# Loading ScalarE's table with logarithm and exponential together, behind the experts of a decoder

## The diff under test

```diff
             act.wait_ge(sem("w_split_dve"), 6)
             nc.scalar.copy(wqb[:, :, 0].rearrange("p c h n -> p c (h n)"), wab[:].rearrange("p c h n -> p c (h n)")).then_inc(sem("wab_moved"), 1)
-            preload(ACT.Ln)
+            nc.scalar.preload_act_table_set("natural_log_exp_and_others")
```

## The program it belongs to

```python
def _layernorm(x, axis=-1, eps=1e-05):
    m = jnp.mean(x, axis=axis, keepdims=True)
    v = jnp.var(x, axis=axis, keepdims=True)
    return (x - m) / jnp.sqrt(v + eps)
...
    x = x + _L0_attn_ref(_layernorm(x, axis=-1), ...)   # Fourier attention
    x = x + _L0_xattn_ref(_layernorm(x, axis=-1), ...)  # long convolution
    x = x + _L0_ffn_ref(_layernorm(x, axis=-1), ...)    # 8 experts, 2 a row, GELU
    x = x + _L1_attn_ref(_layernorm(x, axis=-1), ...)   # latent attention, rotary, softmax
    x = x + _L1_xattn_ref(_layernorm(x, axis=-1), ...)  # int8 cross attention, softmax
    x = x + _L1_ffn_ref(_layernorm(x, axis=-1), ...)    # ternary network, SiLU
```

## Baseline

| what | value |
|---|---|
| median of 3 runs | 777.13 us (776.04 to 778.58) |
| span of the profiled execution, first to last instruction | 774.9 us |
| TensorE (PE) busy | 590.2 us, 76% |
| VectorE (DVE) busy | 459.4 us, 59% |
| ScalarE (ACT) busy | 319.3 us, 41% |
| GpSimd (POOL) busy | 257.2 us, 33% |
| mean granted TensorE clock | 0.887 of full speed |
| granted clock from 388 to 427 us | 0.78 |

### Profiler output for the unedited kernel

The page is one execution under the profiler, slowest core; times in us unless marked ns, Lnnn a source line. Parts: engine busy times, 40 slices in busy tenths (PEclk is TensorE's granted clock), DMA queues, the critical chain, the costliest instruction groups (busy, mean ns, idle before and its releaser), DMA issues.

```text
span 774.9 us, 12670 instructions
## 1 busy us (share of the span) xinstructions
PE 590.2 (76%) x4241; PEld 425.4 (55%) x4242; DVE 459.4 (59%) x998; ACT 319.3 (41%) x747; POOL 257.2 (33%) x300
## 2 busy tenths in 40 slices
PE   3857896447499999999356989899889677763674
PEld 3446343434288888898223656576575265542332
DVE  3677999672544555455254453535365736767686
ACT  1511200423333333333254654717473535555454
POOL 4930687656000000000366863909423300000000
PEclk9969999555699999999878999999999889895698
DMA  7694202455401101110242000000001300000000
GB/s 273 222 369 154 87 0 66 152 173 207 156 29 54 54 27 54 54 55 19 62 129 65 1 0 2 1 1 0 1 1 47 117 1 3 2 2 1 0 27 27
DMA packets 34251, 52.17 MB, mean 67 GB/s; under 512 B 3097, under 2 KB 24161, under 8 KB 33825
## 3 DMA queue, kind: packets, MB, share of 16 engines
q1 hardware_dynamic: 31680, 43.49, 16.9%
q0 software_dynamic: 2528, 8.13, 2.9%
HBM read 40.60 MB, written 11.01 MB: 67 GB/s over the span
## 4 chain that ended last, share of the span: by engine, by line
PE 52%; DVE 16%; POOL 12%; ACT 11%; issue 4%; DMA 3%; another core or an unknown queue 0%; SPq 0%; ACTq 0%; DVEq 0%
PE bank L1536 16%; PE bank L1549 5%; PE bank L1685 4%; POOL sm L509 3%; POOL rq L502 3%; POOL qs L504 2%; POOL rq L500 2%; PE bank L1415 2%; ACT pT L805 2%; PE bank L1444 2%; PE bank L1446 2%; PE bank L1445 2%; DMA wraw<-in_L_ffn_W 1%; PE bank L1845 1%; PE bank L1946 1%
## 5 line engine op out<-in xcount | busy, mean ns | idle before, releaser
L659 ACT ACTIVATE hf<-bank,be 128x256 f32<-128x256 f32 x120 | 50.4, 471 | 79.4 <-PE bank L1536 73.1
L1536 PE MATMUL bank<-h,wsp 128*128 128x256 f16 x720 | 81.3, 273 | 2.2 <-DVE h L1090 1.5
L490 POOL DMA_INDIRECT yg<-expert_rows,pos x16 | 15.5, 970 | 192.5 <-DMA expert_rows<-yb 188.0
L1536 PEld LDWEIGHTS bank<-h,wsp 128*128 x720 | 69.6, 98 | 12.1 <-issue 3.9
L1088 DVE CAST h<-hf 128x512 f16<-128x512 f32 x60 | 25.6, 427 | 65.8 <-ACT hf L659 64.3
L704 ACT ACTIVATE sm<-sm,nm 128x128 f32<-128x128 f32 x128 | 49.8, 394 | 1.0 <-DVE nm L1201 1.0
L472 POOL TENSOR_TENSOR kvp<-xnT,cxT 128x512 f32<-128x512 f32 x32 | 35.7, 1137 | 42.3 <-ACT xnT L563 32.4
L569 ACT CAST wsp<-wraw 128x2048 f16<-128x2048 f32 x12 | 22.6, 1900 | 63.5 <-DMA wraw<-in_L_ffn_W 63.5
L449 POOL TENSOR_TENSOR wsp<-wraw,wsp 128x512 f16<-128x512 f32 x40 | 45.8, 1178 | 8.7 <-ACT wsp L569 8.4
L1198 DVE SCALAR_TENSOR_TENSOR sm<-bank,const 128x512 f32<-128x512 f32 x32 | 22.1, 691 | 38.5 <-PE bank L1652 38.5
L1536 PE MATMUL bank<-xgT,wsp 128*128 128x256 f16 x360 | 44.2, 282 | 0.1
(11 more groups left out here) (295 smaller groups left out, 1342.7 us busy)
## 6 DMA issues: line engine op xcount, KB each, us to landing
wraw<-in_L_ffn_W SPq DMA_DIRECT2D x16, 512.0 KB
wraw<-in_L_ffn_W SPq DMA_DIRECT2D x8, 1024.0 KB
sorted_rows<-early POOLq DMA_DIRECT2D x2, 1920.0 KB, 16.6
xg<-sorted_rows SPq DMA_DIRECT2D x15, 256.0 KB, 2.8
expert_rows<-yb SPq DMA_DIRECT2D x15, 256.0 KB, 2.2
cxT<-in_ctxT SPq DMA_DIRECT2D x2, 1024.0 KB, 9.1
tap<-in_taps SPq DMA_DIRECT2D x1, 2048.0 KB, 13.9
x<-in_x SPq DMA_DIRECT2D x1, 1024.0 KB, 5.9
```

Source lines behind the costliest of these rows:

```text
L659: last = nc.scalar.activation(hf[:, p, SLOTS * k:SLOTS * k + SLOTS], bank[2 * (layer - 1) + p][:, SLOTS * k:SLOTS * k + SLOTS], ACT.Gelu, ...
L1536: last = nc.tensor.matmul(b[:, SLOTS * (f % 2):SLOTS * (f % 2) + SLOTS], w[a_][:, c, P * f:P * f + P], inp[:, b_, c, :], start=(c == 0 and ...
```

## Expected

The prediction took one serial path of VectorE and ScalarE, with exposed table loads, to bound the latent attention's start. Its terms, 5.5 + 1.3 + 1.3 = 8.1 us less, gave 769.1 us; it predicted 769.0, between 766.4 and 772.4 us.

## Timing with the edit

New time over old: 0.9952, so close to no change.

The changed kernel took 773.93 us (median of 22 executions, 767.01 to 777.60), the kernel before 777.33 us beside it (median of 22, 772.57 to 780.83). The ratio is 0.9952 with a 95% interval of 0.9931 to 0.9973: 3.4 us faster, where 8.1 were forecast. Executions of one kernel differ by up to 10.6 us, three times the effect. Part of that lies ahead of the edit: in the nine traces kept of this case the last copy of the experts starts anywhere from 372.6 to 376.2 us, in code that is the same in all. Over the 22 executions of the changed kernel the span goes with TensorE's mean granted clock, from 765.2 us at 0.890 to 775.8 us at 0.876; a straight line through them falls by 6.7 us for 0.01 of clock and leaves 1.0 us of scatter where the spans alone have 2.8.

A forecast was written before the change was run, and what follows sets the result against it.

The forecast's parts named there:

- All loads of Ln and Exp behind the experts go, and one stays: From the experts' end to Silu's preload: one joint table set removes all loads of lines 556 and 558, 1.28 us each.
- The first stretch gives 5.8 us, counted as 5.5: Start of the latent attention, four pairs: exposed loads leave the path, about 5.8 us; 5.5 since third pair's gathers land just in time.
- the second pair's lead at 0.6 us: Latent attention, second pair: VectorE starts only about 0.6 us earlier, its last gather taking about 2.7 us to land.
- The last two layer norms give 1.3 us each: Before the cross attention 1.26 us of load and before the ternary network 1.28 us leave the path.
- The clock may return a little or take some back, counted as nothing: TensorE's granted clock, 0.78 in the first stretch, may return or take back a little with less idle time; no size given.

## Afterwards

### Why the prediction was wrong: the loads were priced right, the clock was left at nothing

The direction was right, the size was not. The forecast was 8.1 us less time, 769.0 us, between 766.4 and 772.4; the measured gain was 3.4 us, 773.93 against 777.33. The main cause: the chain of waits did lose 7.8 us of table loads (5.3, 1.2 and 1.3), and TensorE's granted clock took a large part back, 3.5 us between the two traces and 2.2 to 2.6 us by the mean clocks of all executions.

- **All loads of Ln and Exp behind the experts go, and one stays.** Right: the changed trace has no load at either line, one behind the experts, and 14.4 us less busy time of ScalarE. By the Trainium skill, page "ScalarE: Activation LUTs", section "Table sets: the hidden batching unit", one set holds Exp and Ln together, so that Ln followed by Exp needs one load; the trace agrees.
- **The first stretch gives 5.8 us, counted as 5.5.** Nearly right as a price of the loads: the query copy behind the fourth pair came 5.3 us earlier, once the 0.5 us is taken off that the trace led by before the changed code began. The gathers, which were thought to cap the second pair's lead at 0.6 us, did not: the landing time of 2.7 us was added to the end of the last gather's instruction, though the chain counts it from its start, so that the cap was put 0.9 us too late. In the changed trace that instruction starts at 387.49 us, and VectorE's add runs at 390.57 us without a wait. Of the 5.3 us, 4.4 were left at the first scores, because the matmuls in between left their idle wait at half clock and took 0.8 us longer to come out of it.
- **The last two layer norms give 1.3 us each.** Right where the load was: the changed trace's lead grew from 4.0 to 5.2 us over the cross attention's norm and from 6.3 to 7.6 us over the last one. Right behind the first of them 1.1 us was lost again, 0.8 of it in TensorE's transposes, 1.90 us in place of 1.08.
- **The clock may return a little or take some back, counted as nothing.** This is the step that failed: a term of the sum set to zero that measured 2.2 to 3.5 us. In the two traces the lead ran 5.8 us at the query copy, 3.8 at the first output projection, 6.3 at the last output of the cross attention, 7.6 behind the last removed load and 4.8 at the end, 0.5 of it there from before the edit; what it lost between loads it lost in stretches whose granted clock was lower (0.95 for 1.00, 0.80 for 0.84, 0.78 for 0.85), and what it won without a load, 2.2 us, in the one whose clock was higher (0.96 for 0.89). The largest loss, 2.5 us, is in the last network, where the same matmuls took 1.89 us in place of 1.04 and 1.69 in place of 0.88 behind equal waits. Over many executions the changed kernel ran at a mean clock of 0.8806 (22 of them), the kernel before at 0.8845 (29). By the line through the changed kernel's executions, 6.7 us for 0.01 of clock, that difference is worth 2.6 us, and by the one through the kernel before's, 5.7 us, 2.2 us; with the 3.7 us between the mean spans this makes 5.9 to 6.3 us at equal clock. The 1.5 to 1.9 us that are missing from 7.8 stay open: the scatter about the lines makes only some 0.3 us in such means. The comparison itself may hide them: by an estimate, 7.8 us of waits taken out of 775 at a clock of 0.5 in place of 0.88 would alone raise the mean by 0.004, as much as 2.6 us by the same line.
- **The range.** It was too narrow for the same reason: from 769.0 up to 772.4 it left 3.4 us for everything that could go wrong, and the clock alone took about that much. Executions of one kernel spread over 10 us.

What was run bears out that the clock moves with such waits, and leaves some of the sizes rough. With 5.13 us of delay added on the chain ahead of the first pair, the kernel took 772.8 us, no more than without: its mean clock was 0.8888, and at equal clock the delay cost 4.1 to 5.3 us. In its one trace, from the end of the experts on, it did cost 3.4 us. With the loads removed in the first stretch alone the mean span fell by 2.5 us of the 5.3, and the clock to 0.8808, beside 0.8845 for the kernel before. With those of the last two norms alone it fell by 2.0 us of the 2.6, at 0.8865. By these means most of the give-back belongs to the first stretch; that isn't settled, as in the trace of the second kernel only 0.2 us of its 2.6 came out, the last network being 3.4 us longer at a clock of 0.77. With unread matmuls fitted into two of TensorE's waits, the two kernels' mean spans lay 8.5 us apart (776.0 and 767.5 us), where the plain kernels lie 3.7 us apart; but the medians lay 5.7 us apart, and without the two shortest of six executions the means would be 4.8 us apart. With longer fills, which themselves delayed both kernels, it was 8.8 us. So the fills point the same way, and give no firm price.

GpSimd did not swallow the lead: with the first stretch's loads alone removed, 3.3 of 4.4 us were still there at the first output projection, and the 1.1 us in between were transposes at half clock behind equal waits on GpSimd.

What stays open is why just these stretches met the lower clock. In the kernel before with unread matmuls a wait of 3.2 us was followed by half clock, in the changed kernel with the same matmuls one of 1.5 us was not; but in the plain kernels the transposes ahead of the first output projection waited 2.8 us in both, matmuls of the last network 1.1 to 1.2 us in both, and they met half clock in the changed one alone. The Trainium skill, "TensorE: Matmul & The Clock Gate", section "What's actually happening", says that the gate is set by how busy TensorE has been and that it watches on a period of its own that doesn't start with the kernel. That would fit equal waits with unequal clocks; no run here shows that period. Each kernel has one trace, so how the clock's share is spread over the stretches on average isn't known, and the comparison at equal mean clock is rough.

### What to carry to other kernels

Functions that alternate on ScalarE belong in one table set, loaded once where the engine is idle; each load that the chain of waits shows is worth its 1.28 us up to the next matmul. Behind that, count with TensorE's clock: in a kernel whose TensorE waits in many short stretches, a change of a few microseconds moves where the clock is low, and a large part of the gain can go with it; here 4.7 of 8.1 us forecast did not come, 2.2 to 3.5 of them by the clock. Compare mean granted clocks over many executions before a small gain or loss is put down to the edit, and widen the range by the spread of one kernel's own executions.

### What the runs showed of the hardware that was not expected

- A delay need not show in the mean. With 5.13 us of table loads added on the chain the mean span was 771.4 us (12 executions) in place of 771.5 (22), at a mean granted clock of 0.8888 in place of 0.8806; such means are known to about 1 us each. In single traces the kernel with the delay was 3.4 us longer behind the experts.
- A load of another table cost 1.283 us and nothing beside it: Ln ended, the load began within 0.02 us, and Exp began within 0.02 us of the load's end (389.17, 389.19 to 390.47, 390.49 us). The Trainium skill, "ScalarE: Activation LUTs", section "What ACT_TABLE_LOAD costs", puts a drain of about 1.38 us on top, 2.66 us a switch; here the measurement decides, and shows none on the chain.
- Ln and Exp took 203 to 206 ns from the joint table as from their own, and the softmax's exponential of a 128x128 tile 394 ns in both kernels.
- A full clock bought with unread matmuls did not last: held at 1.00 up to the first scores, it was 0.94 in the stretch behind them.
